# A vision tower with a two-of-32 expert layer: routing in two equal blocks of 16 tiles, slots summed in PSUM

## The chip, the cores and the metric

The kernel runs on one core of one Trainium2 chip. The metric is the device time of one execution in microseconds (us), lower is better. TensorE is called PE, VectorE DVE, ScalarE ACT, GpSimd POOL, SyncE SP.

## What is computed

64 images of 128 x 128 pixels become 64 patches each, 4096 tokens of 128 features, in float32. The reference, cut to its three layers:

```python
g = noisy_linear(patches, W1); x = g * tanh(softplus(g)) * noisy_linear(patches, W2)
h = x @ W3.T + b + position_code
h = h + attention(layernorm(h))            # 8 heads of 16, scores from distances of q to q
xt = layernorm(h)
sel = sigmoid(xt @ expert_sel.T)           # [T, 32]
sel_val, sel_idx = top_k(sel, 2)
w = zeros(T, 32).at[arange(T), sel_idx].add(sel_val)
hid = relu(einsum('td,edh->teh', xt, keys))
h = h + einsum('teh,te,ehv->tv', hid, w, values)
```

The kernel computes the last layer for the two chosen experts of each token only. It sorts tokens by expert, works through them in tiles of 128 rows that belong to one expert each, and gathers the two result rows of each token.

## The kernel before, in words

4096 tokens are 32 tiles of 128; four tiles are a group (`GROUPS` = 8, `GT` = 4). Instructions of each engine run in the order in which they are written; semaphores tie the engines together. There is no scheduler.

**Embedding** (to about 60 us): patches, weights, all experts' keys and values are loaded; `linear` and `embed` on PE, with ACT and DVE, make `h`.

**Attention**, one iteration `g` of a loop per group. On PE it holds, for three groups at once: `t_ot(g-1)` (transposes of the heads' results, L1129), `t_x(g+1)` (transposes of the next group's input, L1041), `t_s(g, 0)` (scores of two heads rows, L1099), `t_y(g-1)` (projection, L1141), `t_qv(g+1)` (L1052), `t_s(g, 1)`, then `t_o` (L1113), `t_x2(g-1)` (L1149), `t_l(g-1)` (expert logits, L1156) and transposes of the next q. ACT has the exponentials (L461) and the reciprocal roots of the second normalisation (`e_rstd2`, L483), DVE the second normalisation (`d_ln2`, L830) and `d_top` (the two best experts of each token; `hot`, L867, is 1 where an expert is chosen).

**Routing**, in two blocks: block 0 has 20 tiles (groups 0 to 4), block 1 has 12. For each block DVE adds the two choices to a mask (`d_route_mask`, L883); PE multiplies it with ones (how many tokens of each tile chose an expert) and with a triangle (how many before this one in its tile), `t_tt`, L1168. DVE copies both out of PSUM (`d_route_load`, L890) and in `d_route` (L899 to L919) makes running sums, rounds each expert's count up to whole tiles of 128 by comparing with `thr`, and reads off the two slots of each token (`pos_u`) with a product and a reduction for each of the two choices. Block 0 is routed in iteration 6, which has an order of its own, with the scores ahead of the projection. `t_row` and `d_etab` (L1175, L924) make `etab`, which tells the expert of each tile of sorted rows.

**Scatter** (POOL, L318): for each tile and choice one indirect DMA writes 128 normalised rows to `xg_dram` at their slots; 40 for block 0, 24 for block 1.

**Chunks**: 18 of block 0 and 14 of block 1, 32 in all, of four tiles each. SP loads a chunk's rows (`load_chunk`, L240; the first waits for the attention's last results, since the rows' memory is shared with it), PE transposes them (`f_tp`, L1264), DVE copies the four experts' keys (`key_copy`, L969, expert numbers read from `etab` into registers with a range check), PE multiplies (`f_m1`, L1278), ACT applies relu, PE multiplies with the values (`f_m2`, L1297, expert numbers read by `m2_experts`, L1287), ACT copies to SBUF (L582) and stores to `y_dram` (L589). In the PE loop the second matmuls of chunk n - 1 stand behind the transposes of chunk n + 1 and the first matmuls of chunk n:

```python
for n in range(CHUNKS):
    if n + 1 < CHUNKS:
        f_tp(n + 1)
...
    if n >= 1:
        m2_experts(n - 1)
    f_m1(n)
    if n >= 1:
        f_m2(n - 1)
```

**Gather** (POOL, L324): two indirect DMAs a tile bring the result rows; those of a block wait for all its stores. DVE combines (`combine`, L977 and L980), between the key copies of later chunks, and SP stores the output.

## Time and profile before

| | us |
|---|---|
| median of three runs | 360.55 (359.6 to 367.32) |
| the profiled execution | 360.07 |
| its span, first to last instruction | 358.3 |
| busy: PE, DVE, ACT, POOL | 241.7, 183.4, 166.8, 150.5 |

The profile is of one execution. A page gives busy times, the clock that PE was granted in slices, and the chain of work that ended last; a timeline lists an engine's instructions with start and length and, in brackets, the idle time before one and what released it. Idle time matters only on an engine that others wait for.

### The profile page before, as it was taken

What the parts mean: (1) busy time and instruction counts of PE and PEld (TensorE: products, weight loads), DVE (VectorE), ACT (ScalarE), POOL (GpSimd) and SP (SyncE); (2) the same over time, 40 slices, a digit from 0 to 9 for tenths busy, and PEclk for the clock granted to TensorE, in tenths of its full rate; (3) what the DMA queues carried; (4) which work ended last, traced back from release to release, by engine and by line L of the source; (5) the groups of instructions that cost most, each with busy time, mean ns of one, the idle gap of its engine ahead of it and who ended that gap; (6) DMA issues with size and microseconds to landing.
All of it is one profiled execution on the core that took longest, in us unless ns stands there. A gap on an engine that the chain in (4) does not pass through costs nothing.

```text
span 358.3 us, 8767 instructions
## 1 busy us (share of the span) xinstructions
PE 241.7 (67%) x2944; PEld 200.7 (56%) x2944; DVE 183.4 (51%) x739; ACT 166.8 (47%) x355; POOL 150.5 (42%) x166
## 2 busy tenths in 40 slices
PE   1899955989999996957764208999998798000000
PEld 0355544868889885736653108989987787000000
DVE  4168996248778768597364760322222445323221
ACT  2279978657668765314231003766666365000000
POOL 5504555000000000007777777770005777777771
PEclk9999986899999999586886556999999899655555
DMA  5999960000000000001111119897878586533331
GB/s 164 392 400 399 385 256 1 4 2 2 4 4 4 2 4 3 2 1 47 53 54 51 51 61 306 238 277 197 229 208 221 149 230 187 136 81 81 84 84 45
DMA packets 51306, 45.68 MB, mean 127 GB/s; under 512 B 4288, under 2 KB 42816, under 8 KB 51008
## 3 DMA queue, kind: packets, MB, share of 16 engines
q1 hardware_dynamic: 30272, 28.34, 24.0%
q0 software_dynamic: 4096, 8.40, 8.1%
q10 hardware_dynamic: 16896, 8.39, 8.0%
q8 instruction: 25, 0.41, 0.5%
q14 instruction: 17, 0.14, 0.1%
HBM read 22.04 MB, written 23.07 MB: 126 GB/s over the span
## 4 chain that ended last, share of the span: by engine, by line
PE 43%; POOL 27%; issue 11%; DVE 8%; DMA 6%; ACT 3%; POOLq 0%; ACTq 0%; DVEq 0%
POOL arena_a L324 15%; POOL xg_rows L318 11%; PE bank L1013 7%; PE bank L1278 5%; PE bank L1099 5%; PE bank L1297 4%; PE bank L1113 3%; PE bank L1052 3%; PE bank L1141 3%; PE bank L1264 2%; DMA arena_a<-y_rows,pos_u 2%; DMA y_rows<-arena_b 2%; PE bank L1079 2%; PE bank L1024 2%; PE bank L1069 1%
## 5 line engine op out<-in xcount | busy, mean ns | idle before, releaser
L318 POOL DMA_INDIRECT xg_rows<-xn,pos_u x64 | 62.0, 969 | 117.8 <-DVE pos_u L919 98.9
L324 POOL DMA_INDIRECT arena_a<-y_rows,pos_u x64 | 60.8, 949 | 47.6 <-DMA y_rows<-arena_b 28.4
L969 DVE COPY arena_b<-keys_sb 128x128 f32 x128 | 21.2, 241 | 62.0 <-issue 38.1
L1278 PE MATMUL bank<-arena_b 128*128 128x128 f32 x256 | 38.1, 295 | 5.9 <-DVE arena_b L969 3.2
L1278 PEld LDWEIGHTS bank<-arena_b 128*128 128x128 f32 x256 | 33.1, 202 | 11.3 <-issue 10.3
L1297 PE MATMUL bank<-values_sb,arena_b 128*128 x256 | 34.8, 280 | 0.4 <-issue 0.4
L568 ACT ACTIVATE arena_b<-bank 128x512 f32<-128x512 f32 x32 | 19.1, 597 | 33.4 <-PE bank L1264 18.9
L1297 PEld LDWEIGHTS bank<-values_sb,arena_b 128*128 128x128 f32 x256 | 32.0, 196 | 0.6 <-issue 0.6
L1013 PE MATMUL bank<-arena_a,wn_t 128*128 128x512 f32 x64 | 30.4, 626 | 2.3 <-DVE wn_t L645 2.3
L977 DVE SCALAR_TENSOR_TENSOR h<-arena_a,topw,h 128x128 f32<-128x128 f32 x32 | 11.2, 351 | 38.5 <-DMA arena_a<-y_rows,pos_u 38.5
L1264 PE MATMUL bank<-ident,arena_b 128*128 128x128 f32 x128 | 20.6, 289 | 13.1 <-DMA arena_b<-xg_rows 13.1
L582 ACT ACTIVATE arena_b<-bank 128x512 f32<-128x512 f32 x32 | 19.1, 598 | 11.2 <-PE bank L1297 7.6
L1264 PEld LDWEIGHTS bank<-ident,arena_b 128*128 128x128 f32 x128 | 16.3, 151 | 13.9 <-DMA arena_b<-xg_rows 13.8
L575 ACT ACTIVATE arena_b<-bank 128x512 f32<-128x512 f32 x32 | 19.0, 594 | 7.0 <-PE bank L1278 5.9
L1013 PEld LDWEIGHTS bank<-arena_a,wn_t 128*128 128x128 f32 x64 | 12.5, 203 | 16.6 <-issue 13.6
L461 ACT ACTIVATE arena_a<-bank 128x512 f32<-128x512 f32 x32 | 17.4, 597 | 5.5 <-PE bank L1099 5.5
L1099 PE MATMUL bank<-arena_a,arena_b 32*64 32x64 f32 x1024 | 19.9, 233 | 0.0
L1099 PEld LDWEIGHTS bank<-arena_a,arena_b 32*64 32x64 f32 x1024 | 17.7, 145 | 3.8 <-issue 3.8
L286 POOL TENSOR_TENSOR rstd<-veps,mhalf 128x4 f32<-128x4 f32 x8 | 8.3, 1040 | 26.3 <-DVE veps L703 26.3
L1141 PE MATMUL bank<-wp,arena_b 64*64 64x128 f32 x256 | 18.8, 305 | 0.7 <-ACT arena_b L490 0.7
L1113 PE MATMUL bank<-arena_b,arena_a 128*64 128x34 f32 x512 | 18.7, 229 | 0.0
L1052 PE MATMUL bank<-wqv,arena_b 128*128 128x256 f32 x64 | 18.5, 439 | 0.0
(144 smaller groups left out, 450.3 us busy)
## 6 DMA issues: line engine op xcount, KB each, us to landing
xg_rows<-zeros SPq DMA_DIRECT2D x32, 256.0 KB, 5.3
arena_b<-xg_rows SPq DMA_DIRECT2D x32, 256.0 KB, 3.7
y_rows<-arena_b ACTq DMA_DIRECT2D x32, 256.0 KB
arena_a<-patches_t SPq DMA_DIRECT2D x8, 512.0 KB, 9.2
keys_sb<-keys_t SPq DMA_DIRECT2D x1, 2048.0 KB, 13.3
values_sb<-values_t SPq DMA_DIRECT2D x1, 2048.0 KB, 17.6
tokens_out<-arena_a SPq DMA_DIRECT2D x8, 256.0 KB, 2.4
xg_rows<-xn,pos_u POOLq DMA_INDIRECT x64, 2.2
```

The source lines that it names most:

```text
L318: pool.indirect_dma_start(xg_dram[b], bass.IndirectOffsetOnAxis(ap=pos_u[:, k, t:t + 1], axis=0), xn[:, t, :], None).then_inc(S[f"scat{b}" ...
L324: pool.indirect_dma_start(yg[:, t % YR, k, :], None, y_dram[int(t >= BT[0])], bass.IndirectOffsetOnAxis(ap=pos_u[:, k, t:t + 1], axis=0))\
L568: act.activation(xgT[:, n % 2], banks[n % 2][:, :], ACT.Copy).then_inc(S["rowsT_copied"], 1)
L969: dve.tensor_copy(keyc[:, n % 2, t:t + 1, :], keys_sb[:, bass.ds(e, 1), :]).then_inc(S["keys_copied"], 1)
L1013: mm = pe.matmul(banks[2 + 2 * u + a][:, :], wn_t[:, a, f, :], xT[:, f, GTOK * n:GTOK * n + GTOK], start=(f == 0), stop=(f == 1))
L1052: pe.matmul(banks[1 + t // 2][:, 256 * (t % 2):256 * (t % 2) + 256], xnT[:, g % 2, P * t:P * t + P], wqv[:, :], start=True, stop=True)\
L1099: mm = pe.matmul(banks[3 + r][L * b:L * b + L, c:c + L], aT[rows, g % 2, f, ts], bT[rows, g % 2, f, ts], start=True, stop=True)
L1113: mm = pe.matmul(o_ps[L * k:L * k + L, t, :, f, :], probs[:, 2 * p + k, t, f, :], vbd[:, g % 2, t, :, v:v + VW], start=True, stop=True)
L1141: mm = pe.matmul(banks[7][r, D * t:D * t + D], oT[r, 0, c:c + L], wp2[r, k, :], start=(k == 0), stop=(k == 1))
L1264: mm = pe.transpose(banks[n % 2][:, P * t:P * t + P], xg[:, n % XR, t], ident[:, :])
L1278: mm = pe.matmul(banks[2 + n % 2][:, P * t:P * t + P], keyc[:, n % 2, t], xgT[:, n % 2, P * t:P * t + P], start=True, stop=True)
L1297: mm = pe.matmul(banks[4 + n % 2][:, P * t:P * t + P], hexT[:, n % 2, P * t:P * t + P], values_sb[:, bass.ds(e, 1), :].rearrange("p a d -> ...
```

## The change

Both blocks have 16 tiles, so block 0 is routed one iteration earlier, in iteration 5, and all iterations have one order. Each group's mask is made in `d_top`, in bf16, with the expert as the inner index. PE no longer gives counts for each tile: `t_count` sums 16 tiles' masks into one row of counts, `t_before` accumulates in one PSUM bank the triangle's result and, for each tile, the counts of the tiles before it, and `t_first` adds each expert's first row to the same bank. The counts are rounded up by adding 127 and shifting right by 7. DVE reads slots off that bank in two halves of eight tiles, with both choices in one product; the scatters wait for each half. Each block has 32 scatters, 16 chunks, 32 gathers. Chunk rows and their transposes lie in the memory of the patches, so the first load does not wait for the attention; keys' copies take other memory. The range checks on the expert numbers are left out. `combine` starts five chunks into block 1 (before: two).

```diff
-    BLOCKS = 2
-    RG = GROUPS * 5 // 8
-    BT = (RG * GT, TILES - RG * GT)
+    GB = (4, 4)
+    BLOCKS = len(GB)
+    BT = tuple(GT * n for n in GB)
...
+    LAG = 5
...
+    V_BANK, N_BANK, N_BANK_LAST = 6, 5, 7
...
-        hot = sb("hot", [P, 2, E, TILES])
+        hot = sb("hot", [P, 2, TILES, E], BF16)
+        mask = sb("mask", [P, TILES, E], BF16)
...
         XR = 6
-        xg = arena_b[:, o:o + XR * GTOK].rearrange("p (u t d) -> p u t d", u=XR, t=GT)
+        o = 8 * GTOK
+        xg = arena_a[:, o:o + XR * GTOK].rearrange("p (u t d) -> p u t d", u=XR, t=GT)
...
-                if n == 0:
-
-                    sp.wait_ge(S["heads_in_psum"], 2 * GROUPS)
...
-            pool.wait_ge(S["slots_done"], 1)
             pool.wait_ge(S["zero_done"], 16 * CHUNKS)
...
+            for b in range(BLOCKS):
+                for w in range(2):
+                    pool.wait_ge(S["slots_done"], 2 * b + w + 1)
+                    at = FIRST[b] + w * BT[b] // 2
+                    for t in range(at, at + BT[b] // 2):
+                        for k in range(2):
+                            scatter(b, t, k)
...
+                dve.tensor_tensor(hot[:, :, ts, :], iota_e[:, :].unsqueeze(1).unsqueeze(1).to_broadcast([P, 2, GT, E]),
+                                  idxf[:, :, :].rearrange("p t k -> p k t").unsqueeze(3).to_broadcast([P, 2, GT, E]),
+                                  ALU.is_equal).then_inc(S["hot_done"], 1)
+                dve.wait_ge(S["hot_done"], 2 * (g + 1))
+                dve.tensor_tensor(mask[:, ts, :], hot[:, 0, ts, :], hot[:, 1, ts, :], ALU.add).then_inc(S["mask_done"], 1)
...
+            def d_route_units(b):
+
+                n_ps = banks[N_BANK if b < BLOCKS - 1 else N_BANK_LAST]
+                dve.wait_ge(S["counts_ps"], b + 1)
+                step(dve.tensor_scalar(count_up[:, :], n_ps[:, 0:E], float(P - 1), None, ALU.add))
+                step(dve.tensor_scalar(units[:, 1:E + 1], count_up[:, :], 7, None, ALU.logical_shift_right))
+                dve.tensor_tensor_scan(first_unit[:, :], onesE[:, :], units[:, 0:E], 0.0, ALU.mult, ALU.add)\
+                   .then_inc(S["first_units"], 1)
+                dve.wait_ge(S["first_units"], b + 1)
+                step(dve.tensor_scalar(begun[:, :], first_unit[:, :], part_no[:, 0:1], None, ALU.is_le))
+                dve.tensor_reduce(ecol[:, :], begun[:, :], AX_X, ALU.add).then_inc(S["tile_expert_col"], 1)
+
+            def d_route_slots(b):
+
+                hb = BT[b] // 2
+                dve.wait_ge(S["slots_ps"], b + 1)
+                for w in range(2):
+                    ts = slice(FIRST[b] + w * hb, FIRST[b] + w * hb + hb)
+                    first = banks[V_BANK][:, E * w * hb:E * (w + 1) * hb].rearrange("p (t e) -> p t e", e=E)
+                    step(dve.tensor_tensor(prod[:, w, :, 0:hb, :], hot[:, :, ts, :],
+                                           first.unsqueeze(1).to_broadcast([P, 2, hb, E]), ALU.mult))
+                    step(dve.tensor_reduce(posf[:, w, :, 0:hb], prod[:, w, :, 0:hb, :], AX_X, ALU.add))
+                    dve.tensor_copy(pos_u[:, :, ts], posf[:, w, :, 0:hb]).then_inc(S["slots_done"], 1)
...
-                if g == RG + 2:
-                    d_etab(0)
-                if g == RG + 1:
-                    d_route_load(0)
-                    d_route(0)
+                if g - 2 in LAST:
+                    b = LAST.index(g - 2)
+                    d_route_units(b)
+                    d_route_slots(b)
+                    d_etab(b)
...
-                    etab[0:1, b, c * GT:c * GT + GT], engines=[mybir.EngineType.DVE], min_val=0, max_val=E - 1)
+                    etab[0:1, b, c * GT:c * GT + GT], engines=[mybir.EngineType.DVE], min_val=0, max_val=E - 1,
+                    skip_runtime_bounds_check_because="1 to E of the E experts begin at or before a unit, and d_etab takes one off")
...
+                if g - 2 in LAST and p == 1:
+                    b = LAST.index(g - 2)
+                    pe.wait_ge(S["slots_done"], 2 * (b + 1))
+                    pe.wait_ge(S["tile_expert_done"], b + 1)
...
+            def t_count(b):
+
+                g = LAST[b]
+                pe.wait_ge(S["mask_done"], g + 1)
+                if b < BLOCKS - 1:
+                    pe.wait_ge(S["heads_done"], 2 * (g + 2))
+                else:
+                    pe.wait_ge(S["sel_exp"], GROUPS)
+                n_ps = banks[N_BANK if b < BLOCKS - 1 else N_BANK_LAST]
+                for i in range(BT[b]):
+                    mm = pe.matmul(n_ps[:, 0:E], ones_bf[:, :], mask[:, FIRST[b] + i, :],
+                                   start=(i == 0), stop=(i == BT[b] - 1))
+                mm.then_inc(S["counts_ps"], 1)
+
+            def t_before(b):
+
+                g, bt = LAST[b], BT[b]
+                pe.wait_ge(S["probs_ready"], 4 * min(g + 2, GROUPS))
+                pe.matmul(banks[V_BANK][:, 0:E * bt], tri[:, :],
+                          mask[:, FIRST[b]:FIRST[b] + bt, :].rearrange("p t e -> p (t e)"), start=True, stop=False)
+                for i in range(bt - 1):
+                    pe.matmul(banks[V_BANK][:, E * (i + 1):E * bt].rearrange("p (t e) -> p t e", e=E), ones_bf[:, :],
+                              mask[:, FIRST[b] + i, :].unsqueeze(1).to_broadcast([P, bt - 1 - i, E]),
+                              start=False, stop=False)
+
+            def t_first(b):
+
+                pe.wait_ge(S["first_units"], b + 1)
+                pe.matmul(banks[V_BANK][:, 0:E * BT[b]].rearrange("p (t e) -> p t e", e=E), ones_bf[:, :],
+                          first_unit[:, :].unsqueeze(1).to_broadcast([P, BT[b], E]), start=False, stop=True)\
+                  .then_inc(S["slots_ps"], 1)
```

`t_first` of the last group's block stands ahead of the first chunk's transposes on PE, as `t_tt` did.

The order on PE around the routing of block 0. Before, in iteration 6; `mb` is the mask of 20 tiles, `tri` the triangle:

```order
L1079 MATMUL bank<-ident,b_tok 128x128 x8
L1168 MATMUL bank<-mb,ones_bf 128x320 x2
L1041 MATMUL bank<-ident,xn 128x128 x4
L1099 MATMUL bank<-arena_a,arena_b 64x64 x64
L1168 MATMUL bank<-mb,tri 128x320 x2
L1129 MATMUL bank<-ident,arena_b 128x128 x4
L1052 MATMUL bank<-wqv,arena_b 128x256 x4
L1141 MATMUL bank<-wp,arena_b 64x128 x16
L1113 MATMUL bank<-arena_b,arena_a 64x2x17 x16
```

Now, in iteration 5 (line numbers of the changed kernel: L1089 is `t_ot`, L1001 `t_x`, L1063 the scores, L1101 the projection, L1012 `t_qv`):

```order
L1089 MATMUL bank<-ident,arena_b 128x128 x4
L1001 MATMUL bank<-ident,xn 128x128 x4
L1130 MATMUL bank<-mask,ones_bf 128x32 x16
L1138 MATMUL bank<-mask,tri 128x512
...
L1141 MATMUL bank<-mask,ones_bf 128x32
L1063 MATMUL bank<-arena_a,arena_b 64x64 x32
L1148 MATMUL bank<-first_unit,ones_bf 128x512
L1156 MATMUL bank<-ident,ecol 1x128
L1101 MATMUL bank<-wp,arena_b 64x128 x16
L1012 MATMUL bank<-wqv,arena_b 128x256 x4
L1063 MATMUL bank<-arena_a,arena_b 64x64 x32
```

The scores are in two parts again, the projection is back ahead of `t_qv`, and 32 small bf16 matmuls stand between `t_x` and the first scores (in the place of "..." 14 of L1141, from 128x480 down).

The order on DVE in the same place. Before, between `d_top(4)` and `d_ln2(5)`, from the copies out of PSUM on:

```order
L890 COPY rt<-bank 128x320 x4
L899 SCALAR_TENSOR_TENSOR rt<-scan_keep,rt 128x640
L901 TENSOR_TENSOR rt<-rt 128x640
L903 TENSOR_TENSOR rt<-rt,thr 128x640
L905 TENSOR_REDUCE cnt<-rt 128x32
...
L914 TENSOR_TENSOR rt<-rt 128x640
L917 TENSOR_TENSOR rt<-rt,hot 128x640
L918 TENSOR_REDUCE posf<-rt 128x20
L917 TENSOR_TENSOR rt<-rt,hot 128x640
L918 TENSOR_REDUCE posf<-rt 128x20
L919 CAST pos_u<-posf 128x2x20
L830 TENSOR_TENSOR h<-bank,h 128x512
```

Now, between `d_top(3)` and `d_ln2(4)`:

```order
L863 TENSOR_SCALAR count_up<-bank 128x32
L864 TENSOR_SCALAR units<-count_up 128x32
L865 SCALAR_TENSOR_TENSOR first_unit<-onesE,units 128x32
L868 TENSOR_SCALAR begun<-first_unit,part_no 128x32
L869 TENSOR_REDUCE ecol<-begun 128x1
L878 TENSOR_TENSOR prod<-hot,bank 128x512
L880 TENSOR_REDUCE posf<-prod 128x16
L881 CAST pos_u<-posf 128x2x8
L878 TENSOR_TENSOR prod<-hot,bank 128x512
L880 TENSOR_REDUCE posf<-prod 128x16
L881 CAST pos_u<-posf 128x2x8
L887 TENSOR_SCALAR etab<-bank 1x128
```

Operations on 640 elements have become operations on 512 and on 32, and the expert table is now made at once, not an iteration later.

## Rows read from the trace of the kernel before

**Rows 1.** The page, part 4: the chain that ended last, share of the span by line.

```profile
POOL arena_a L324 15%; POOL xg_rows L318 11%; PE bank L1013 7%; PE bank L1278 5%; PE bank L1099 5%; PE bank L1297 4%; PE bank L1113 3%; PE bank L1052 3%; PE bank L1141 3%; PE bank L1264 2%; DMA arena_a<-y_rows,pos_u 2%; DMA y_rows<-arena_b 2%; PE bank L1079 2%; PE bank L1024 2%; PE bank L1069 1%
```

**Rows 2.** Timeline of POOL, 140 to 358 us: start, length, engine, line, operation, [idle before <-releaser].

```profile
161.19 1.19 POOL L318 DMA_INDIRECT xg_rows<-xn,pos_u  x1 [98.56 <-DVE pos_u L919]
...
211.12 0.95 POOL L318 DMA_INDIRECT xg_rows<-xn,pos_u  x1 [0.30 <-issue]
212.38 0.96 POOL L318 DMA_INDIRECT xg_rows<-xn,pos_u  x1 [0.30 <-DVE pos_u L919]
...
241.49 0.96 POOL L318 DMA_INDIRECT xg_rows<-xn,pos_u  x1 [0.30 <-issue]
270.86 0.98 POOL L324 DMA_INDIRECT arena_a<-y_rows,pos_u  x1 [28.41 <-DMA y_rows<-arena_b]
...
349.88 0.94 POOL L324 DMA_INDIRECT arena_a<-y_rows,pos_u  x1 [0.30 <-issue]
```

**Rows 3.** Timeline of DVE, 108 to 250 us: selection and routing.

```profile
129.16 0.49 DVE L867 TENSOR_TENSOR hot<-iota_e,idxf 128x128 f32<-128x128 f32 x2
131.13 0.69 DVE L830 TENSOR_TENSOR h<-bank,h 128x512 f32<-128x512 f32 x1 [1.48 <-PE bank L1141]
...
201.71 0.56 DVE L883 TENSOR_TENSOR mb<-hot 128x384 bf16<-128x384 f32 x1
...
206.12 0.55 DVE L905 TENSOR_REDUCE cnt<-rt 128x32 f32<-128x384 f32 x1
...
211.63 0.42 DVE L919 CAST pos_u<-posf 128x24 uint32<-128x24 f32 x1
```

**Rows 4.** Timeline of PE, 110 to 200 us: groups 4 to 7.

```profile
114.13 0.60 PE L1129 MATMUL bank<-ident,arena_b 128*128 128x128 f32 x4
...
126.86 0.60 PE L1129 MATMUL bank<-ident,arena_b 128*128 128x128 f32 x4
...
128.03 1.16 PE L1099 MATMUL bank<-arena_a,arena_b 32*64 32x64 f32 x64
...
143.34 0.45 PE L1168 MATMUL bank<-mb,ones_bf 128*128 128x320 bf16 x2 [3.58 <-issue]
143.61 1.03 PE L1041 MATMUL bank<-ident,xn 128*128 128x128 f32 x4
...
173.08 0.63 PE L1129 MATMUL bank<-ident,arena_b 128*128 128x128 f32 x4 [2.64 <-DVE etab L924]
...
187.43 3.68 PE L1141 MATMUL bank<-wp,arena_b 64*64 64x128 f32 x32 [0.69 <-ACT arena_b L490]
```

**Rows 5.** Weight loads by line and shape, engine PEld.

```profile
L1168 PEld LDWEIGHTS bank<-mb,ones_bf 128*128 128x128 bf16 x3 | 0.2, 98 | 7.5 <-issue 7.5
```

**Rows 6.** The page, part 2: granted TensorE clock in 40 slices of 8.96 us, in tenths.

```profile
PEclk9999986899999999586886556999999899655555
```

**Rows 7.** The chain in order of time, 205 to 275 us: start, length, what.

```profile
211.12 2.23 DMA xg_rows<-xn,pos_u
213.36 2.88 DMA arena_b<-xg_rows
216.28 1.97 PE bank L1264 x8
...
267.04 3.03 DMA y_rows<-arena_b
```

**Rows 8.** Timeline of PE, then of DVE, in the chunk stage.

```profile
246.44 1.13 PE L1278 MATMUL bank<-arena_b 128*128 128x128 f32 x8
...
248.90 1.13 PE L1278 MATMUL bank<-arena_b 128*128 128x128 f32 x8
...
265.00 1.06 PE L1297 MATMUL bank<-values_sb,arena_b 128*128 x8
...
276.99 0.35 DVE L977 SCALAR_TENSOR_TENSOR h<-arena_a,topw,h 128x128 f32<-128x128 f32 x1 [3.50 <-DMA arena_a<-y_rows,pos_u]
```

**Rows 9.** The page, part 5: key copies: count, busy us, mean ns, idle before.

```profile
L969 DVE COPY arena_b<-keys_sb 128x128 f32 x128 | 21.2, 241 | 62.0 <-issue 38.1
```

More of the change, by code:

```diff
@@ L41, in vit_tower_kernel, with block_of @@
     EPS = 1e-5
-    ROW_AT = 3
-    H0 = E * BT[0] // 2
-    ROUTE_PARTS = (((0, 7, slice(0, H0)), (0, 2, slice(H0, 2 * H0)), (1, 7, slice(0, H0)), (1, 2, slice(H0, 2 * H0))),
-                   ((0, 6, slice(0, E * BT[1])), (1, 7, slice(0, E * BT[1]))))
-    assert H0 <= 512 and E * BT[1] <= 512
-    def block_chunk(n):
-        return (0, n) if n < SCH[0] else (1, n - SCH[0])
+    V_BANK, N_BANK, N_BANK_LAST = 6, 5, 7
+    def block_chunk(n):
+        b = 0
+        while n >= SCH[b]:
+            n -= SCH[b]
+            b += 1
+        return b, n
+    def block_of(t):
+        return max(b for b in range(BLOCKS) if t >= FIRST[b])
     xg_dram = [nc.dram_tensor(f"xg_rows{b}", [SCH[b] * GTOK, D], F32, kind="Internal").ap()
@@ L519, in _ @@
                 nxt, old = g + 1 < GROUPS, g >= 1
-                if g == RG + 1:
+                if old:
+                    e_oT(g - 1)
+                if nxt:
                     e_xT(g + 1)
-                    for r in range(4):
-                        e_exp(g, r)
-                    e_oT(g - 1)
+                e_exp(g, 0)
+                e_exp(g, 1)
+                if nxt:
                     e_sq(g + 1, 0)
@@ L877, in step @@
                 dve.wait_ge(S["route_steps"], rd[0])
-            def d_route_mask(b):
-                bs = slice(FIRST[b], FIRST[b] + BT[b])
-                dve.wait_ge(S["hot_done"], 3 * (RG if b == 0 else GROUPS))
-                dve.tensor_tensor(mb_all[:, 0:E * BT[b]].rearrange("p (e t) -> p e t", e=E),
-                                  hot[:, 0, :, bs], hot[:, 1, :, bs], ALU.add).then_inc(S["mask_done"], 1)
-            def d_route_load(b):
-                for i, (k, bank, part) in enumerate(ROUTE_PARTS[b]):
-                    dve.wait_ge(S["counts_ps"], len(ROUTE_PARTS[0]) * b + i + 1)
-                    dve.tensor_copy(rt_all[:, k, part], banks[bank][:, 0:part.stop - part.start])\
-                       .then_inc(S["counts_copied"], 1)
@@ L985, in _ @@
             dve.wait_ge(S["ld_exp"], 32)
[L986 removed]
+            dve.wait_ge(S["qv_in_psum"], GT * GROUPS)
             key_copy(0)
@@ L1286, in m2_experts @@
                 b, c = block_chunk(n)
+                if c == 0:
+                    pe.wait_ge(S["tile_expert_done"], b + 1)
                 _, held[n] = nc.values_load_multi_w_load_instructions(
-                    etab[0:1, b, c * GT:c * GT + GT], engines=[mybir.EngineType.PE], min_val=0, max_val=E - 1)
+                    etab[0:1, b, c * GT:c * GT + GT], engines=[mybir.EngineType.PE], min_val=0, max_val=E - 1,
+                    skip_runtime_bounds_check_because="1 to E of the E experts begin at or before a unit, and d_etab takes one off")
             def f_m2(n):
@@ L1306, in _ @@
             pe.wait_ge(S["heads_done"], 2 * GROUPS)
-            for i in range(len(ROUTE_PARTS[1])):
-                t_tt(1, i)
+            t_count(BLOCKS - 1)
+            t_before(BLOCKS - 1)
+            t_first(BLOCKS - 1)
+            t_row(BLOCKS - 1)
             f_tp(0)
```

201 lines of the change are left out of this document (56 added, 145 removed).

## The prediction

> **What bounds the kernel now.** I read the chain that ended last, then the timeline of the engine it names, then the engines that release it. The chain puts POOL's gathers (L324) and scatters (L318) at its head [rows 1]: look there for an engine with few instructions and a large share. POOL's timeline shows why [rows 2]. One indirect DMA starts every 1.26 us, whatever else runs: the 40 scatters of block 0 from 161.19, the 24 of block 1 from 212.38, then 64 gathers from 270.86 to 349.88, 1.254 us apart. That is some 161 us of work for POOL, and it comes in two trains with 28.41 us between them. The program therefore ends when POOL got its first slots, plus its work, plus its gaps. Two numbers matter: when the slots of the last tokens are known, and how long it is from there to the end. In the kernel before, the cast that gives the last slots ends at 211.63 + 0.42 = 212.05 [rows 3], and 146.25 us pass from there to the span's end at 358.3.
>
> Why are the slots so late? One attention group takes 126.86 - 114.13 = 12.73 us on PE [rows 4]. Group 6, which holds the routing of block 0, takes far more: from 143.34 - 3.58 = 139.76 to 173.08 - 2.64 = 170.44, that is 30.7 us, and then PE waits 2.64 for the expert table. The 3.58 us are PE waiting for the choice of experts of the group before.
>
> **The change, part by part.** I call S the time at which the first half of block 1's slots is ready (the scatters start there now).
>
> *Group 5 takes the routing, group 6 is a plain one.* Block 0 is now tiles 0 to 15, so it is routed in iteration 5. PE comes to the counts at 128.03 [rows 4], but needs the mask of group 3, whose selection DVE ends with the two `hot` operations, until 129.65 [rows 3]. The new one makes 256 elements at once: by the two `hot` operations of 128 elements (0.245 us each) and a reduction of 384 (0.55 [rows 3]), so about 1.2 ns an element and 0.09 fixed, that is 0.40 us, and the mask of 128 elements 0.3. So the mask is there at 129.9 and PE starts at 130.0, 2.0 late.
>
> Then come 16 count matmuls of 32 columns. The trace has none that small in bf16. Two of 320 columns take 143.61 - 143.34 = 0.27 us, or 0.42 ns a column [rows 4], which gives 0.2 us for all 16; their weight load alone takes 0.098 us [rows 5], which gives 1.6. With 32 columns the weight load is the longer part, so I take 1.6. The 16 matmuls of the running sum have 512 + 480 + ... + 32 = 4352 columns: 1.8 us by the column, 2.1 with the weight load as the least for the short ones; I take 2.1. The scores then start at 133.7 and take 1.1. One matmul of 512 columns (0.25 with its start) gives the slots to DVE at about 135.2.
>
> DVE does each half in a product and a reduction of 512 elements (0.70 each by the same line) and a small cast (0.2): 1.65 us. First half at 136.9, second at 138.5, expert table at 138.8. Queued behind this on DVE is the normalisation of group 4, which in a plain group starts at 131.13 [rows 3] and now at 138.8; behind that stands ScalarE's reciprocal root and the second half of the exponentials, in ScalarE's order. PE's second scores wait for slots and table too, but are due only after its projection and q/v matmuls at about 139. So the group ends about 7.4 late. Bounds: 6 (counts at 0.2) and 18, which is what routing cost group 6 before (30.7 - 12.7). Before's route was 14 operations on 640 elements and four copies out of PSUM; now it is four long ones of 512 and five on 32, so I stay near the low end.
>
> Group 7 starts at 126.86 + 2 x 12.73 + 7.4 = 159.7 instead of 173.08: 13.4 earlier. This is the largest term.
>
> *From there to S.* Group 7 and the last projection take 187.43 + 3.68 - 173.08 = 18.0 us on PE [rows 4]; I leave that: 177.7. From there to the mask it was 201.71 + 0.56 - 191.11 = 11.2 [rows 3]; the mask is now of one group, so 10.8: 188.5. From mask to slots it was 9.8. Now it is 7.9: PE stands at the lower of its two clock levels there [rows 6] (digits 6 5 5), so counts 1.7, running sum 4352 columns at twice 0.42 ns = 3.65, the last matmul 0.45, hand-overs 0.4, first half 1.65. So S = 196.4, against 212.05.
>
> *From S to the end.* First scatter at S + 0.3. There are 32 instead of 24, 1.262 apart, so the last starts at S + 39.4. It lands after 2.23 and the first chunk of block 1 is loaded and on PE after another 2.9 [rows 7]: S + 44.6. PE's order now decides: the second matmuls of chunks 14 and 15, the last of block 0, stand behind the transposes of chunks 16 and 17, so block 0's results cannot be whole before block 1's first rows are loaded. These matmuls take about 5.5 us more (a bit over two chunks of 248.90 - 246.44 = 2.46, less what can be done early [rows 8]). From the end of chunk 17's second matmuls (265.00 + 0.9) to the first gather it was 4.96 us, 3.03 of them the store [rows 8, 7, 2]. So gathers start at S + 55.1. 32 of them take 40.1: S + 95.2. Block 1's chunks are stored at S + 50.1 + 16 x 2.46 + 5.0 = S + 94.5, so they don't hold POOL up. The last gather starts at S + 95.2 + 31 x 1.254 = S + 134.1, and the span ends 8.42 after that, as it does now (358.3 - 349.88): S + 142.5. Before it was 146.25.
>
> *What costs and gives nothing.* Loading block 0's chunks without waiting for the heads: its rows are loaded by about 180, under the attention, but PE reaches chunk 0 only after the routing of block 1, at about S. Its 16 chunks then take 40 us and end just before S + 44.6; POOL's scatters hide them. If that cover went, PE would be late by what chunks exceed 44 us. The range checks (eight instructions per load of expert numbers, on PE and DVE) go from a loop that stands beside POOL's gathers; they can give up to the 0.2 us a chunk by which 2.46 exceeds PE's 2.23 of matmuls, and POOL is late next anyway. LAG sets the first combination at chunk 21, S + 50.1 + 5 x 2.46 = S + 62.4 on DVE. Its rows arrive 6.1 us after the first gather (276.99 - 270.86), at S + 61.2, so nothing queued behind it, the key copies, waits. The memory sets and the iota at the start: 0.1 us.
>
> *A rule that speaks against it.* More scatters now run beside VectorE's copies: those of a chunk take 21.2 / 32 = 0.66 us [rows 9]. Between 212.38 and 241.49, 23 scatters start 1.266 us apart with key copies beside them; between 211.12 and 212.38 it is 1.26 [rows 2]. The Trainium skill (SBUF — State Buffer, "SBUF: two separate sides") says that a VectorE copy of fp32 inside SBUF takes the port pair that it shares with GpSimd as an exclusive lock, and that descriptors of a GpSimd DMA wait till it ends. By that rule the scatters of after would wait for every key copy beside them, which is rival 4 below; the spacing of the rows speaks against it, and no run here shows such a wait.
>
> **Sum.** S + 142.5 with S = 196.4 gives a span of 338.9, 19.4 less. The profiled execution took 360.07, 1.8 more than its span, so 340.7; the median of the runs is 360.55, half a microsecond above it. I say 341. A measurement of this kernel can tell about 2% from no change, that is below 353.3 or above 367.8.
>
> **Rivals.**
> 1. *The clock falls in group 5.* PE idles 2 us at 128, and after its 3.58 us of idleness in group 6 the slice from 143.3 stands at 0.5 [rows 6]. Against it: the idle time is shorter, and the counts follow at once. Eight microseconds at half clock cost about 4, and once more in group 7: 346.
> 2. *PE and DVE wait for each other.* Scores wait for slots, slots for the last matmul, the normalisation for both; if group 5 is stretched by 18 as group 6 was, S is 10.6 later: 351. Against it: four long DVE operations instead of 14.
> 3. *Faster still.* Clock stays up in group 7 and at the end: the running sum 1.8 less, the last projection 1.7 less, the leftover matmuls 1 less: 336.
> 4. *Key copies hold POOL up.* The copies of 16 chunks, 10.6 us [rows 9], come on top of the 32 scatters: 352. Against it: 1.266 us a scatter beside copies and 1.26 without [rows 2].
> 5. *Slower than before.* The clock stays at its lower level from 130 through groups 5 to 7. If all of a group's 12.73 us were matmul time, each would take 12.73 more, three of them 38: 379. It decides once more than 27 us of matmul time run at half clock. Against it: the slice after 152 is back at 0.8 [rows 6].
> 6. *It doesn't do what it says:* the half slots don't start the scatters early, because POOL waits for something else. That costs 1.65, inside the range.
>
> **How the numbers follow.** Forecast 0.62 (by itself 337 to 345), rival 1 0.13, rival 2 0.10, rival 3 0.10, rival 4 0.02, rival 5 0.03. The range 334 to 349 leaves out rivals 2, 4 and 5 and the edge of the others. Faster by over 2%: all but rival 5 and the upper part of 2 and 4, 0.92; within 2% 0.05; slower 0.03.
>
> **What would show it.** Right: first scatter near 137; group 7's first transposes on PE near 160; the cast of block 1's first slots near 196; gathers from about 251 in one unbroken train of 64, 1.25 apart, to about 331. Wrong: a second gap of POOL inside the gathers (then block 1's chunks bound the end), a wait of PE over 3 us in iteration 5, or group 6 longer than 13 us. If S is right and the end is not, the error lies in PE's order around chunks 15 to 17.

## The result and the profile after

| | before | after |
|---|---|---|
| median, us | 360.94 (4 runs) | 345.14 (4 runs, 341.02 to 345.83) |
| ratio | | 0.955, 95% interval 0.945 to 0.965 |
| profiled execution / its span, us | 360.07 / 358.3 | 345.32 / 343.6 |
| mean granted clock of TensorE | 0.834 | 0.836 |

Faster by 4.5%, 4 us above the forecast of 341 and inside the range of 334 to 349. A second set of four runs on another chip gave 341.79 (338.78 to 343.95), ratio 0.949 (0.940 to 0.957). Here and below, ratios and intervals leave out executions over 1.5% longer than the fastest of their kernel; medians don't.

POOL's timeline of after answers to [rows 2]: start, length, engine, line, operation, idle time before and what ended it.

```profile
142.67 1.19 POOL L315 DMA_INDIRECT xg_rows<-xn,pos_u  x1 [79.04 <-DVE pos_u L881]
...
182.28 0.95 POOL L315 DMA_INDIRECT xg_rows<-xn,pos_u  x1 [0.31 <-issue]
199.06 0.96 POOL L315 DMA_INDIRECT xg_rows<-xn,pos_u  x1 [15.83 <-DVE pos_u L881]
...
238.30 0.96 POOL L315 DMA_INDIRECT xg_rows<-xn,pos_u  x1 [0.30 <-issue]
255.63 0.98 POOL L321 DMA_INDIRECT arena_a<-y_rows,pos_u  x1 [16.38 <-DMA y_rows<-arena_b]
...
334.49 0.94 POOL L321 DMA_INDIRECT arena_a<-y_rows,pos_u  x1 [0.30 <-issue]
```

The 32 scatters of block 1 start 13.3 us earlier than the 24 did (199.06 against 212.38). POOL's 28.41 us of idle time before the gathers are now 16.38, since 8 scatters more fill 10 of them; the gathers then run unbroken, 1.25 us apart. So the way from the last slots to the end has hardly changed: 343.6 - 199.06 = 144.5 us against 145.9. Of the 14.7 us by which the span is shorter, 13.3 lie in front of S.

In before, two things came together at that mark: the last slots were cast at 212.05, and the fortieth scatter of block 0 ended at 211.12 + 0.95 = 212.07. An earlier S alone would not have let POOL go on sooner, nor PE, which stood in front of chunk 0 until those scatters were over and their rows loaded:

```profile
216.28 1.97 PE L1264 MATMUL bank<-ident,arena_b 128*128 128x128 f32 x8 [13.12 <-DMA arena_b<-xg_rows]
```

In after, block 0's scatters end at 182.28 + 0.95 = 183.23, and PE takes up its chunks at 197.36 without such a wait. Both bounds had to move, S and the end of block 0's scatters.

PE's timeline of after, to be held beside [rows 4], shows it. First the routing of block 0 in iteration 5, then that of block 1 and the first chunks, then the border between the blocks.

```profile
131.60 0.60 PE L1089 MATMUL bank<-ident,arena_b 128*128 128x128 f32 x4
132.20 0.63 PE L1001 MATMUL bank<-ident,xn 128*128 128x128 f32 x4
134.63 0.56 PE L1130 MATMUL bank<-mask,ones_bf 128*128 128x32 bf16 x16 [1.80 <-DVE mask L849]
135.04 0.38 PE L1138 MATMUL bank<-mask,tri 128*128 128x512 bf16 x1
135.26 3.16 PE L1141 MATMUL bank<-mask,ones_bf 128*128 128x480 bf16 x15
138.35 1.39 PE L1063 MATMUL bank<-arena_a,arena_b 32*64 32x64 f32 x64
139.68 0.39 PE L1148 MATMUL bank<-first_unit,ones_bf 128*128 128x512 bf16 x1
...
178.14 3.68 PE L1101 MATMUL bank<-wp,arena_b 64*64 64x128 f32 x32 [0.69 <-ACT arena_b L486]
...
192.54 0.58 PE L1130 MATMUL bank<-mask,ones_bf 128*128 128x32 bf16 x16 [3.06 <-DVE mask L849]
...
193.34 3.40 PE L1141 MATMUL bank<-mask,ones_bf 128*128 128x480 bf16 x15
...
197.36 1.09 PE L1236 MATMUL bank<-ident,arena_a 128*128 128x128 f32 x8
...
230.50 1.06 PE L1272 MATMUL bank<-values_sb,arena_b 128*128 x8
243.25 1.12 PE L1236 MATMUL bank<-ident,arena_a 128*128 128x128 f32 x4 [11.69 <-DMA arena_a<-xg_rows]
244.15 1.91 PE L1250 MATMUL bank<-arena_a,arena_b 128*128 128x128 f32 x8
245.86 1.91 PE L1272 MATMUL bank<-values_sb,arena_b 128*128 x8
...
249.18 1.06 PE L1272 MATMUL bank<-values_sb,arena_b 128*128 x8
```

The first transposes of iterations 6 and 7 stand at 151.29 and 164.03. So iteration 5 takes 19.69 us, 6.96 more than a plain one, and iteration 6 is plain (12.74). Before, iterations 5 and 6 took 173.08 - 126.86 = 46.2 us; now 32.4. (131.60 itself is 4.7 us later than 126.86; run e5 shows that this is no effect of the change.) At the border PE waits 11.69 us for block 1's first rows with block 0's last matmuls behind them, and then runs on the lower clock (1.91 us for eight matmuls that take 1.06 on the upper).

### The profile page after: what moved, and what is told of

It is laid out like the page before. It is cut to its first block, busy times and chain, and to the rows that moved or that the text cites. A ratio compares the mean times of both kernels' runs of the same rounds, so it can differ in the third digit from the quotient of the medians.

```text
span 343.6 us, 8353 instructions
## 1 busy us (share of the span) xinstructions
PE 240.9 (70%) x3004; PEld 201.3 (59%) x3004; DVE 170.9 (50%) x721; ACT 164.2 (48%) x355; POOL 150.1 (44%) x165
## 4 chain that ended last, share of the span: by engine, by line
PE 43%; POOL 20%; DVE 11%; DMA 9%; issue 8%; ACT 5%; POOLq 0%; ACTq 0%; DVEq 0%
POOL arena_a L321 10%; POOL xg_rows L315 9%; PE bank L973 8%; DMA y_rows<-arena_b 6%; PE bank L1063 5%; PE bank L1101 5%; PE bank L1077 4%; PE bank L1012 4%; PE bank L1116 3%; PE bank L1039 2%; PE bank L1141 2%; PE bank L1029 2%; DMA arena_a<-y_rows,pos_u 2%; ACT arena_b L566 1%; PE bank L1109 1%
## 5 line engine op out<-in xcount | busy, mean ns | idle before, releaser
L931 DVE COPY arena_b<-keys_sb 128x128 f32 x128 | 22.4, 248 | 53.4 <-PE bank L1250 49.2
L1250 PE MATMUL bank<-arena_a,arena_b 128*128 128x128 f32 x256 | 35.4, 282 | 2.4 <-ACT arena_a L552 2.4
L552 ACT ACTIVATE arena_a<-bank 128x512 f32<-128x512 f32 x32 | 19.0, 597 | 34.6 <-PE bank L1236 21.0
L1250 PEld LDWEIGHTS bank<-arena_a,arena_b 128*128 128x128 f32 x256 | 31.9, 196 | 3.6 <-ACT arena_a L552 3.4
L973 PE MATMUL bank<-arena_a,wn_t 128*128 128x512 f32 x64 | 31.5, 645 | 2.3 <-DVE wn_t L624 2.3
L1236 PE MATMUL bank<-ident,arena_a 128*128 128x128 f32 x128 | 19.9, 281 | 11.7 <-DMA arena_a<-xg_rows 11.7
L566 ACT ACTIVATE arena_b<-bank 128x512 f32<-128x512 f32 x32 | 19.2, 599 | 8.7 <-DMA y_rows<-arena_b 6.8
L457 ACT ACTIVATE arena_a<-bank 128x512 f32<-128x512 f32 x32 | 17.4, 598 | 12.0 <-PE bank L1063 11.9
L1236 PEld LDWEIGHTS bank<-ident,arena_a 128*128 128x128 f32 x128 | 15.6, 146 | 12.1 <-DMA arena_a<-xg_rows 11.9
L559 ACT ACTIVATE arena_b<-bank 128x512 f32<-128x512 f32 x32 | 19.0, 593 | 2.6 <-PE bank L1250 2.6
L1063 PE MATMUL bank<-arena_a,arena_b 32*64 32x64 f32 x1024 | 20.0, 230 | 0.3 <-issue 0.3
L1063 PEld LDWEIGHTS bank<-arena_a,arena_b 32*64 32x64 f32 x1024 | 17.7, 141 | 4.2 <-issue 3.7
L1101 PE MATMUL bank<-wp,arena_b 64*64 64x128 f32 x256 | 18.7, 305 | 0.7 <-ACT arena_b L486 0.7
L1012 PE MATMUL bank<-wqv,arena_b 128*128 128x256 f32 x64 | 18.7, 443 | 0.6 <-ACT arena_b L408 0.6
```

The costliest lines, as they stand in the source:

```text
L566: act.activation(yb[:, n % 2].rearrange("p t d -> p (t d)"), banks[4 + n % 2][:, :], ACT.Copy)\
L931: dve.tensor_copy(keyc[:, n % 2, t:t + 1, :], keys_sb[:, bass.ds(e, 1), :]).then_inc(S["keys_copied"], 1)
L973: mm = pe.matmul(banks[2 + 2 * u + a][:, :], wn_t[:, a, f, :], xT[:, f, GTOK * n:GTOK * n + GTOK], start=(f == 0), stop=(f == 1))
L1012: pe.matmul(banks[1 + t // 2][:, 256 * (t % 2):256 * (t % 2) + 256], xnT[:, g % 2, P * t:P * t + P], wqv[:, :], start=True, stop=True)\
L1063: mm = pe.matmul(banks[3 + r][L * b:L * b + L, c:c + L], aT[rows, g % 2, f, ts], bT[rows, g % 2, f, ts], start=True, stop=True)
L1101: mm = pe.matmul(banks[7][r, D * t:D * t + D], oT[r, 0, c:c + L], wp2[r, k, :], start=(k == 0), stop=(k == 1))
```

## The experiments

Each kernel is the one after with the edit shown, unless it says before. The runs fall into three sets (e1 to e4, e5 to e8, e9 to e11), each on one chip with runs of before beside it, whose medians were 365.9, 363.8 and 364.1 us; so ratios are compared rather than times. Since the start of what the change touches differs between executions (run e5), the traces are compared from a mark: t5, the first transposes of iteration 5; S', the first scatter of the last block; G, the first gather; and the span's end.

| run | median us | ratio to before (95%) | t5 | S' - t5 | G - S' | end - S' |
|---|---|---|---|---|---|---|
| before | 360.94 | 1 | 126.86 | 85.5 | 58.5 | 145.9 |
| after | 345.14 | 0.955 (0.945 to 0.965) | 131.60 | 67.5 | 56.6 | 144.5 |
| e5 after again | 341.79 | 0.949 (0.940 to 0.957) | 126.68 | 65.8 | 56.5 | 144.5 |
| e1 routed later | 338.77 | 0.933 (0.921 to 0.944) | 129.47 | 64.1 | 56.4 | 144.4 |
| e6 counts after scores | 340.29 | 0.943 (0.933 to 0.954) | 127.75 | 65.7 | 55.4 | 143.9 |
| e2 finish at border | 336.55 | 0.927 (0.919 to 0.935) | 129.27 | 68.6 | 40.6 | 137.1 |
| e3 checks back | 343.32 | 0.947 (0.938 to 0.956) | 126.94 | 67.6 | 58.0 | 146.4 |
| e4 before, no checks | 362.67 | 0.995 (0.990 to 1.001) | 131.43 | 89.4 | 53.3 | 140.8 |
| e7 before, 16 and 16 | 366.40 | 1.016 (1.005 to 1.027) | 126.76* | 90.1 | 57.2 | 147.2 |

(* worked out: iteration 4 at 114.03 plus a plain 12.73, since this kernel has another order in iteration 5.)

**e7: the split alone, with the old routing.**

```diff
-    RG = GROUPS * 5 // 8
+    RG = GROUPS // 2
...
-                if n >= SCH[0] + 2:
-                    combine(n - SCH[0] - 2)
-            for t in range(SCH[1] - 2, TILES):
+                if n >= SCH[0] + 5:
+                    combine(n - SCH[0] - 5)
+            for t in range(SCH[1] - 5, TILES):
```

> The kernel before, with blocks of 16 and 16 tiles instead of 20 and 12 (and its combinations three chunks later, as after has them); its routing by VectorE, its range checks and its waits stay. Theory (the gain is the shorter routing, not the split): one group is stretched by 15 to 18 us as before, one iteration earlier; S stays within 2 us of the kernel before; 8 more scatters behind S cost 10 us, two chunks fewer before the gathers give 5 to 8 back: the same time as the kernel before within 4 us. Rival (the split gives most of it): 8 to 15 us less than the kernel before.

Measured: 1.6% slower than before, some 6 us by the ratio and 2.6 by the medians (363.8 in this set), where the same within 4 us was expected. PE's timeline of this kernel shows the old routing around iterations 5 and 6:

```profile
130.37 0.58 PE L1168 MATMUL bank<-mb,ones_bf 128*128 128x256 bf16 x2 [3.44 <-issue]
136.36 1.09 PE L1129 MATMUL bank<-ident,arena_b 128*128 128x128 f32 x4 [0.73 <-DVE rt L890]
148.48 0.64 PE L1060 MATMUL bank<-v,seq_ones 128*128 128x32 f32 x2 [5.01 <-DVE v L745]
159.74 1.09 PE L1129 MATMUL bank<-ident,arena_b 128*128 128x128 f32 x4 [2.07 <-DVE etab L924]
```

The waits for the mask (3.44), DVE (5.01) and the table (2.07) are all there, as in before (3.58 and 2.64 in [rows 4], and 6.81 for DVE at 163.65); S' - t5 is 90.1, not less than 85.5. So the split into equal halves gives nothing by itself: block 0's scatters are over sooner, and POOL then waits 30.04 us for the last slots. The gain needs the new routing. What the new routing gives with blocks of 20 and 12 tiles, where 40 scatters stand in front of S', was not run, so the split's share beside it is open. (S came 4.6 later where up to 2 was expected.)

**e1: block 0 routed one iteration later**, in 6 instead of 5.

```diff
-                if g - 2 in LAST:
+                if g - 3 in LAST:
```

(likewise in the waits that hang on it.)

> Block 0 is routed one iteration later (in iteration 6 instead of 5); nothing else is changed. Theory (the end hangs on S, the time of the last slots, and the scatters of block 0 only have to be over by then): first scatter some 11 to 13 us later, near 154 instead of 142.67; block 0's 32 scatters end near 194, still before S; PE's wait of 1.80 us for the mask goes, so S and the end come about 2 us earlier: 342 to 344 us. Rival (the early start of the scatters is what pays): the end is later by what the first scatter is later, 355 to 357 us. Second rival (the earlier slot of the stretch saves nothing on clock either way): 345, no change at all.

Measured: the first scatter at 149.70 instead of 142.67 (9.2 us later behind t5; 11 to 13 were expected), and the time is not longer: 0.933, against 0.955 for after (the intervals are apart) and 0.949 for e5 (they overlap). From PE's timeline of this kernel:

```profile
142.81 0.63 PE L1001 MATMUL bank<-ident,xn 128*128 128x128 f32 x4
143.27 0.56 PE L1130 MATMUL bank<-mask,ones_bf 128*128 128x32 bf16 x16
143.89 1.80 PE L1141 MATMUL bank<-mask,ones_bf 128*128 128x480 bf16 x15
```

The wait for the mask is gone and the group is stretched by 3.53 us (142.21 to 158.47) instead of 6.96. In this kernel an early start of block 0's scatters is worth nothing by itself, as long as they are over before S; S decides. The way from S' to the end is the same, 144.4.

**e5: after once more; e6: counts behind the first scores.**

> The kernel after, unchanged, once more, to see what one execution differs from another by. Theory (the first transposes of iteration 5 came at 131.60 instead of 126.86 us by the clock that this execution was granted around 64 to 93 us, not by the change): over executions of these kernels that point lies anywhere from 126.9 to 131.6, and what follows it is the same to 1 us: 212 us from there to the span's end. Rival (the change itself made the early part later): it lies at 131.6 again. Time 341 to 346 us.

The mark t5 lay at 126.68, as in the kernel before (126.86), and in e4, which is the kernel before without its checks, it lay at 131.43. So the 4.74 us by which the profiled execution was late there are no effect of the change. Granted clock in four stretches, first after, then after again, whose last two lie 5 us earlier as the program does there (length, busy us of PE, its weight loads, DVE, ACT and POOL with instruction counts, then PEclk, DMA share, GB/s):

```profile
64.00:68.00 4.00, 3.98 (x74) 3.16 (x72) 0.69 (x1) 1.19 (x2) 0.00 (x0) 0.50 0.02 4
68.00:72.00 4.00, 4.00 (x65) 3.14 (x65) 0.23 (x1) 2.76 (x8) 0.00 (x0) 0.67 0.00 0
...
132.00:136.00 4.00, 2.20 (x26) 1.28 (x25) 3.06 (x23) 1.46 (x3) 0.00 (x0) 0.94 0.01 4
136.00:140.00 4.00, 4.00 (x79) 2.85 (x78) 0.37 (x2) 0.18 (x1) 0.00 (x0) 0.64 0.00 0
```

```profile
64.00:68.00 4.00, 4.00 (x84) 3.12 (x87) 0.00 (x0) 2.94 (x7) 0.00 (x0) 0.90 0.01 4
68.00:72.00 4.00, 4.00 (x135) 3.60 (x134) 2.11 (x7) 3.20 (x10) 0.00 (x0) 1.00 0.02 4
...
127.00:131.00 4.00, 2.14 (x27) 1.36 (x27) 3.07 (x22) 1.54 (x3) 0.00 (x0) 1.00 0.01 4
131.00:135.00 4.00, 4.00 (x102) 3.26 (x101) 1.80 (x4) 1.08 (x2) 0.00 (x0) 1.00 0.02 4
```

With PE as busy, one execution still has the lower clock in much of 64 to 72 us, where the other is back at the upper. After is 1.2 us behind at the first transposes L1001 in this window (65.01 against 63.84), 3.3 at iteration 1 (79.21 against 75.89) and 4.9 at iteration 2, behind a further stretch at the lower clock (0.61 against 1.00 from 80 to 84 us). "The same to 1 us from there" was too narrow: 337.0 - 126.68 = 210.3 against 212.0. Most of that comes from the second pair of lines. The 1.80 us wait for the mask is in both, up to 134.63 and up to 129.70, but the clock fell behind it in one only: there the running sum took 3.16 us, in the other 1.80, and the group was stretched by 6.96 us in the one and by 5.35 in the other. The runs e2 and e3 have the same order up to there and the same wait of 1.80; in both the clock fell (0.65 and 0.64 over 4 us) and the sum took 3.13 and 3.16. So it fell in three of four executions.

```diff
-                if g - 2 in LAST:
-                    t_count(LAST.index(g - 2))
-                    t_before(LAST.index(g - 2))
                 t_s(g, 0)
+                if g - 2 in LAST:
+                    t_count(LAST.index(g - 2))
+                    t_before(LAST.index(g - 2))
```

> In iteration 5 the counts and the running sum stand behind the first scores of the group instead of before them; nothing else is changed. Theory (PE's 1.80 us of waiting for the mask costs twice: itself, and the clock that falls to half behind it, so that the running sum takes 3.3 us instead of 1.9): PE waits 0.6 us or less, the sum takes 1.8 to 2.0 us, the group is stretched by 3.5 to 4.5 us instead of 6.96, and the end comes 2.5 to 3.5 us earlier, as in the run with the later routing. Rival (DVE's slots decide the stretch, whatever PE does before): the stretch stays at 6.5 to 7 us and the time with it.

PE waited 0.71 us instead of 1.80, the sum took 1.80, the stretch was 4.17: as expected against the profiled execution, but only 1.2 better than after again, where the clock had not fallen. "Costs twice" holds in those executions in which it falls. On the time, 1.5 us less than e5, nothing can be told (the intervals overlap).

**e2: finish block 0 before block 1 is begun.** ENDS holds each block's last chunk; ACT's loop has the same form, with the stores.

```diff
             for n in range(CHUNKS):
-                if n + 1 < CHUNKS:
+                if n not in ENDS:
                     f_tp(n + 1)
-                if n >= 1:
+                if n >= 1 and n - 1 not in ENDS:
                     m2_experts(n - 1)
                 f_m1(n)
-                if n >= 1:
+                if n >= 1 and n - 1 not in ENDS:
                     f_m2(n - 1)
-            m2_experts(CHUNKS - 1)
-            f_m2(CHUNKS - 1)
+                if n in ENDS:
+                    m2_experts(n)
+                    f_m2(n)
+                    if n + 1 < CHUNKS:
+                        f_tp(n + 1)
```

> At the border of the blocks PE and ScalarE finish chunks 14 and 15 (second matmuls, copies, stores) before they take up the transposes of chunk 16, which wait for the scatters of block 1. Theory (gathers are late because these matmuls stand behind chunk 16 and 17 in PE's order): the 11.7 us idle time of PE at the border is used, block 0's results are stored near 242, gathers start near 243 instead of 255.6, and then 32 of them are over at 283; block 1's chunks are stored near 289, so POOL now waits about 6 us at that border, and the end comes 5 to 7 us earlier: 338 to 340 us. Rival (the gathers are held by something else, by the landing of the stores or by POOL): gathers stay at 255 and the time at 345. Second rival (the emptied PE pipeline costs what it saves: block 1's chunks are stored only after 295): 345 to 347.

Measured: 336.55. POOL's timeline of this kernel:

```profile
237.07 0.96 POOL L316 DMA_INDIRECT xg_rows<-xn,pos_u  x1 [0.30 <-issue]
238.41 0.98 POOL L322 DMA_INDIRECT arena_a<-y_rows,pos_u  x1 [0.39 <-issue]
...
277.56 1.00 POOL L322 DMA_INDIRECT arena_a<-y_rows,pos_u  x1 [0.30 <-issue]
287.14 0.94 POOL L322 DMA_INDIRECT arena_a<-y_rows,pos_u  x1 [8.58 <-issue]
```

The gathers follow the scatters without a gap: 16 us of idle time are gone at the border, 8.58 come back where the gathers of block 1 wait for its chunks, and the end is 7.4 us nearer to S'. So PE's order was the cause of the late gathers, as the prediction had it, and the end gains a little more than the 5 to 7 us expected.

**e3 and e4: the range checks**, put back into after and taken out of before: in both loads of expert numbers,

```diff
-  min_val=0, max_val=E - 1, skip_runtime_bounds_check_because=...)
+  min_val=0, max_val=E - 1)
```

> The kernel after with the range checks back in the loads of expert numbers on PE and DVE. Theory (checks cost 0.23 us a chunk, and PE has 11.7 us of idle time at the border to pay for block 0's): a chunk takes 2.46 instead of 2.22 us, PE is idle 8 us instead of 11.7 at the border, gathers start 0.5 us later, the end with them: 345.5 to 346.5 us. Rival (the checks stand on the path): 32 chunks x 0.23 = 7.4 us more, 352 us; half of them, up to the border, 349.

> The kernel before with nothing but the range checks taken out. Theory (there the chunks of block 0 come to the border later than the rows of block 1, so PE is the late one and the checks stand on the path): 18 to 20 chunks x 0.23 us = 4.1 to 4.6 us earlier gathers and end: 356 to 356.5 us. Rival (the checks cost nothing in either kernel): 360.5 us.

In after no change of the time can be told (0.947 beside 0.949), though G - S' grows by 1.4 us, a microsecond more than expected, and the way from S' to the end by 1.9: the wait at the border shrinks from 11.69 to 7.14 and pays for the rest. In before the trace is 5.2 us shorter from S' to the first gather (58.5 to 53.3) and 5.1 to the end; there the checks stand on the path. The time shows less of it, 0.995 with an interval that excludes the 0.988 expected. In the profiled execution S' came 3.9 us later behind t5: iteration 6 took 25.53 us instead of 23.70 and group 7 on PE 15.66 instead of 12.57, at a granted clock of 0.63 and 0.61 instead of 0.76 and 0.82. Whether the other executions lost the gain in the same way is open.

**Further: can both kernels be beaten?** The first diff is of e9 and e10, the second of e10 and e11. e8 joins e1 and e2; e9 has three blocks with the finish, a later routing of block 0 (iteration 5), and the counts behind the scores; e10 and e11 take two chunks ahead of the last routing.

```diff
-    GB = (4, 4)
+    GB = (3, 3, 2)
```

```diff
-            t_count(BLOCKS - 1)
-            t_before(BLOCKS - 1)
-            t_first(BLOCKS - 1)
-            t_row(BLOCKS - 1)
             f_tp(0)
             for n in range(CHUNKS):
+                if n == 2:
+                    t_count(BLOCKS - 1)
+                    t_before(BLOCKS - 1)
+                    t_first(BLOCKS - 1)
+                    t_row(BLOCKS - 1)
```

| run | median us | ratio to before (95%) | t5 | S' - t5 | end - t5 |
|---|---|---|---|---|---|
| e8 | 335.52 | 0.925 (0.914 to 0.937) | 129.21 | 64.0 | 207.7 |
| e9 | 332.40 | 0.911 (0.901 to 0.920) | 131.42 | no gap | 201.2 |
| e10 | 332.16 | 0.910 (0.901 to 0.920) | 127.16 | no gap | 201.3 |
| e11 | 346.26 | 0.951 (0.944 to 0.959) | 131.39 | 75.6 | 214.4 |

> Both together: block 0 is routed in iteration 6, and chunks 14 and 15 are finished before chunk 16 is taken up. Theory (the first sets S, the second the way from S to the end, so their gains add): 3 to 3.5 us below the run with the second alone (336.55), that is 333 to 334 us; the gathers of block 1 still wait for their chunks, some 9 us. Rival (with the finish alone POOL already waits 9.6 us for block 1's chunks, and these hang on something that doesn't move with S): 336 us.

The gains don't add; 335.52 can't be told from e2. Its profiled execution took 338.77 us, 3 above the median, so only its waits are read: PE waits 2.53 us for block 0's first rows, whose scatters now end at 190, and POOL 10.38 for block 1's stores. The rival named the second of these waits. The routing can be moved until its scatters lose their cover, and no further.

> Three blocks of 12, 12 and 8 tiles (40 chunks instead of 32) with the finish at each border; block 0 is routed in iteration 5, block 1 in iteration 7 (counts behind the first scores), block 2 at the end. Theory (POOL's 16 us of idle time at the border and the wait for block 1's chunks go, since only 16 scatters and 16 gathers depend on the last block): two groups stretched by 3.5 to 4.5 each, S near 197.5; gathers from S + 39 (14 chunks of block 0, PE-bound); 40 chunks x 2.25 plus the stores hold the last 16 gathers until S + 100 to S + 105; end at S + 130 to S + 134, that is 329 to 333 us. Rival (8 more chunks and a third border cost what the shorter tail saves): 336 to 340 us.

As expected; it beats after clearly (the intervals are apart). Four things differ from after at once, so the share of the third block by itself isn't shown. POOL's timeline of e9:

```profile
218.21 0.95 POOL L317 DMA_INDIRECT xg_rows<-xn,pos_u  x1 [0.30 <-issue]
235.75 1.03 POOL L323 DMA_INDIRECT arena_a<-y_rows,pos_u  x1 [16.59 <-DMA y_rows<-arena_b]
...
273.20 0.99 POOL L323 DMA_INDIRECT arena_a<-y_rows,pos_u  x1 [7.44 <-issue]
```

All 64 scatters run from 137.71 to 218.21 without a break: POOL no longer waits for the last slots at all, and what the gathers wait for is PE's train of 40 chunks (16.59, then 7.44).

> As the run with three blocks, and PE takes the first two chunks of block 0 (transposes, first matmuls, the second ones of chunk 0) before the last routing, where it waits 10 us for the mask of group 7. Theory (this fills idle time of PE and keeps its clock up for the last running sum, 3.6 us at half clock): chunks run 4 to 5 us ahead, S comes up to 1.5 us earlier: 3 to 6 us below the run with three blocks. Rival (VectorE and ScalarE, which also do the last selection, are held by these chunks, so the mask comes later): S later by 1 to 3 us, and the same time or 2 us more.

> Two blocks of 16, block 0 routed in iteration 6, the finish at the border, and the first two chunks before the last routing. Theory (with two blocks the end hangs on block 1's scatters and its 16 chunks, which cannot start before S + 44 us, so chunks done earlier give nothing): only what S gains by the clock, 0 to 1.5 us below the run without (335.5). Rival (PE's chunk train as a whole is the bound): 4 to 5 us less, 330 to 331.

e10 gains nothing. The rival had the time right, but not the way to it. The last mask is not later: behind t5 it is there 1.1 us sooner than in e9 (59.9 against 61.1). But the two chunks keep PE until 190.16, so the counts come 1.8 us later (63.0 against 61.2); and chunk 2's keys stand behind the last slots on DVE, for which PE waits 2.16. Of the 6.7 us by which chunk 0 starts sooner behind t5, 1.1 are left at chunk 2's first matmuls and 0.1 at the first gather. e11 is what neither theory had. From PE's timeline of e11:

```profile
184.12 1.92 PE L1120 MATMUL bank<-selT,arena_b 128*128 128x32 f32 x8 [0.69 <-ACT arena_b L492]
196.63 1.94 PE L1240 MATMUL bank<-ident,arena_a 128*128 128x128 f32 x8 [10.59 <-DMA arena_a<-xg_rows]
...
202.42 0.56 PE L1134 MATMUL bank<-mask,ones_bf 128*128 128x32 bf16 x16
```

With block 0 routed in iteration 6 its first rows reach PE only at 196.63, so PE stood 10.59 us in front of chunk 0 with the last routing queued behind it, and S' came 11.6 us later behind t5 than in e8.

## Why the prediction came out

The path after the change was read rightly: the last scatters start at S, S comes earlier by the shorter routing, and PE's order at the border sets the gathers. Two things were not. The prediction took S for the bound of before too; there the 40 scatters of block 0 ended at the same time (212.07 and 212.05), and chunk 0 waited for them. And it had 3.7 us won between S and the end (146.25 to 142.5), of which the trace shows 1.4 (144.8). Its span of 338.9 stood against 343.6 in one profiled execution and 337.0 in the other. Term by term for the first, with S the end of the first cast, 198.60 + 0.17:

| term | forecast | measured | difference |
|---|---|---|---|
| start of iteration 5, taken over from before | 126.86 | 131.60 | +4.7 |
| stretch of group 5 | 7.4 | 6.96 | -0.4 |
| plain group, group 7 with the last projection | 30.7 | 30.5 | -0.2 |
| to the mask | 10.8 | 10.6 | -0.2 |
| mask to S | 7.9 | 6.3 | -1.6 |
| S to the first gather | 55.1 | 56.9 | +1.8 |
| 64 gathers, to the start of the last | 79.0 | 78.9 | -0.1 |
| last gather to the end | 8.4 | 9.1 | +0.7 |

That the forecast lies close is in part luck. From t5 to S it was 2.4 us too long, from S to the end 2.3 too short, and the two cancel; in after again the same differences are 4.0 and 2.3, and the start of iteration 5 lies where it was forecast.

- *The mis-sized start.* The largest error is the term that was not worked out at all: that the part in front of the change would lie where it lay in one execution of before. Over the traces of twelve executions t5 lay between 126.7 and 131.6. That alone is 5 us, more than the 4 that the likeliest case (337 to 345) allows on either side.
- *The mis-sized counts.* Sixteen count matmuls were put at 1.6 to 1.7 us, by one weight load each; they took 0.41 (134.63 to 135.04), and 0.42 in the last routing. The trace has sixteen weight loads there, of 0.099 us each, but they overlap and take 0.47 us together; adding them up was the error. The true time is nearer to the 0.2 "by the column", and explains 1.3 of the 1.6 us from mask to S. In group 5 the error was hidden: counts and sum together took 3.72 us (134.63 to 138.35), and the forecast was 1.6 + 2.1 = 3.7, because the clock fell and made the sum longer. In after again they took 2.36 (129.70 to 132.06). So the good forecast of the group's stretch is luck as well.
- *Rival 1 came true in part.* The clock did fall behind the wait for the mask, in three of four executions with this order (after, e2 and e3, not e5), and cost 1.6 us, not 4. The rival's own sum is wrong as well: 4 us and as much again would be 349, not 346.
- *S to the first gather.* The order of chunks 14 to 17 was seen (S + 44.6 for chunk 16's rows; measured 243.25 - 198.77 = 44.5). But block 0's chunks were to end just before that, and PE was through with what it could do 11.69 us earlier. The leftover matmuls took longer, since PE ran the first of them on the lower clock behind this wait, to 250.2 or S + 51.5 instead of S + 50.1; the rest is the store.
- *What was to cost nothing did.* Scatters beside key copies are (238.30 - 199.06) / 31 = 1.266 us apart, as in [rows 2]; no wait of rival 4 is seen. Rival 6 is out: the first scatter follows the first cast (141.72) by 1 us and doesn't wait for the second (143.24). For the range checks see e3. Rivals 2 and 5 are not seen; nor is rival 3, since PE ran at a mean clock of 0.58 from 180 to 200 us, and of 0.57 in after again from 174 to 194 us, the same stretch of the program. Some parts of the change were not run by themselves: the masks in bf16, the slots in two halves (block 1's second cast ends 1.5 us behind its first, so that is the most that this can give at S), the place of the chunks' rows and the later combinations.

## What to carry to other kernels

Take two marks, the last input that can't come sooner and the end, and price a change by which side of the first it works on: here a shorter routing, with the blocks that go with it, gave 4.5 to 5%, an earlier start of work that is over in time gave nothing, and eight scatters more, 10 us of work, vanished in a gap. At a border between blocks look at what stands on an in-order engine in front of work that is ready; finishing it first was worth another 2%. Look also at whether a second thing ends at the mark, as block 0's scatters did in before; then both have to move. Moving work later or earlier pays only as long as its cover lasts, and an engine that works in order turns a lost cover into a wait for everything behind it (e11).
